# Gate projections, gate function and the last quarter of the output matrix moved from the projection stage into the scan stage of a four-image network

## The chip, the core and the metric

The kernel runs on one core of one Trainium2 chip. Five engines share the work: TensorE (PE in the profile), VectorE (DVE), ScalarE (ACT), GpSimd (POOL) and SyncE (SP), which issues the transfers. Each runs its own instruction list in order, and they meet only at semaphores. The metric is the device time of one execution in microseconds, the median of several runs; lower is better.

## What is computed

Four images of 128 channels and 32 by 32 points (1024 points, `L`) pass through four blocks, each added to its input: attention with four heads (L0), a binary convolution with a product term (L1), a ternary convolution (L2), and a state-space block (L3), each behind a group normalisation. The change lies in L3:

```python
xs = layernorm(x) * ln_g + ln_b
xz = xs @ W_in
xin, z = split(xz, 2)                     # 256 columns each
xin = silu(conv1d(xin) + conv_b)
dbl = xin @ W_x                           # 8 columns for dt, 16 of B, 16 of C
dt = softplus(dbl[:8] @ W_dt + b_dt)
h = exp(dt * A) * h + dt * B_t * x_t      # 16 states, step by step over 1024 points
y = einsum(h, C_t) + xin * D_skip
out = (y * silu(z)) @ W_out
```

`z` and its `silu` are needed only where `y` is multiplied by it, after half of the scan.

## The kernel before, in words

Every image goes through three stages. In stage A, attention, 32 units (8 chunks of 128 queries by 4 heads) run through a pipeline of slots: scores on PE (lines 789, 790), row maximum on DVE (1078), exponential on ACT (597), transposes on PE (808), copies on ACT (586), and for every fourth unit the sum over keys on PE (819) with a few small steps (832, 837, 1096, 1100, 1108). In stage G the image's other blocks are prepared: L1, L2, the normalisations, and of L3 all up to `dt` and `u = dt * xin`. Stage G of image i is woven into stage A of image i+1: the list `hops` in `build` names the steps of G in order, each with the number of slots after its predecessor, and every engine runs through the slots in `phases_ag`, first the attention part of the slot, then the hops that fall on it. Stage G of the last image has no attention beside it.

The third stage is the scan (`phase_b`), in 32 units `n`, from (half of the 256 channels, quad of four states, tile of 32 channels): 8 quads of four units. For a unit ACT makes two decays (line 672, one for each half of the points, in three PSUM buffers), DVE makes the input from B and `u` (line 1243), and runs two scans (line 1270), POOL multiplies the states by C (line 499, "weighting"), and PE sums over the states (line 948, three units behind) on top of the skip term (line 937), which it puts into the accumulators first. Of the fourth unit of each quad the input is made by POOL (line 492) from a copy of B that ACT takes out of PSUM at the third unit (line 678); POOL makes it ahead of its next weighting. PE spreads B for the next quad (line 924) once that copy is taken. Before the scan PE spreads C for all four quads over two pairs of PSUM banks (line 917, `spread_c`) and ACT copies each into `c_rep` (line 658, `take_c`).

Beside the scan of images 0 and 1 the attention of the image two further on is prepared ("prep"): sum, mean and variance on ACT, `xn` on DVE (line 1066), four projections on PE (756) that are cut into three parts each (ACT 569 and 573, DVE 1074, POOL 480), and stored and loaded back as stacks by SP. Tables with unit numbers (`act_prep`, `pe_prep`, `dve_prep`, `pool_prep`, from `FIRST_PREP`) say at which unit each engine does what. Beside the scan of image 2 the first part of stage G of image 3 runs in the same manner (`early_hops`, three unit numbers for PE, DVE, ACT). Image 3 scans alone.

In the projection hops `("in", c, m)` PE multiplies the normalised image by a quarter of `W_in` (line 889) and DVE copies the result out of PSUM (line 1175): c = 0, 1 into `pre` for the convolution (its taps are lines 1182 and 1185), c = 2, 3 into `gate`. The hop `silu` on ACT loads the table with Silu (line 638), does `xc` twice (638) and the gate once (640), and loads the table of exponential and logarithm again (641):

```python
if hop == "silu":
    for hf in range(DHALVES):
        step(act.activation(xc[:, hf, :], conv[:, hf, :], ACT.Silu, bias=...))
    step(act.activation(gate[:, :, :], gate[:, :, :], ACT.Silu))
    nc.scalar.preload_act_table_set(EXP_LOG_TABLES)
```

`gate` is read at two places: `gate_outputs(0)` (line 1254) after unit 16 and `gate_outputs(1)` after the last unit.

## Time and profile before

| | us |
|---|---|
| median of three runs (1069.69 to 1071.86) | 1069.95 |
| the profiled execution | 1070.3 |
| its span, first to last instruction | 1068.5 |
| PE busy in the span | 795.7 |
| DVE busy | 821.7 |
| ACT busy | 617.2 |
| POOL busy | 383.3 |

No engine is busy throughout. An average over the span says little here, since stages A with G and the scan have different limits; the stretches have to be read one by one. The page's chain that ended last reaches back only to the last microseconds, so that the stage limits have to be read from the waits of each engine. The granted TensorE clock moves between its two levels (0.50 is 1.2 GHz, 1.00 is 2.4 GHz); over the span its mean is 0.886.

### The profile page before, as it was taken

The page shows a single profiled execution, that of the slowest core. Times are in us where ns is not written, and L with a number is a line of the kernel's source. Part 1 is how long each engine was busy: PE and PEld are TensorE (multiplying, and loading weights), DVE is VectorE, ACT ScalarE, POOL GpSimd, SP SyncE. Part 2 cuts the span into 40 slices and gives each one's busy share as a digit, 9 for nine tenths or more (in the row PEclk, how much of TensorE's full clock was granted, in tenths as well). Part 3 has the DMA queues.
Part 4 walks back from the last instruction along what each step waited for, and adds up shares of the span by engine and source line. Part 5 has one row for each costly group of instructions (what it writes and reads, how often), then busy time and mean ns, then how long its engine had stood idle before and what let it go on. Part 6 is the DMA issues. An engine that isn't in the chain of part 4 may idle for free. (4 is left out here: it accounts for less than half of the span.)

```text
span 1068.5 us, 14242 instructions
## 1 busy us (share of the span) xinstructions
PE 795.7 (74%) x4792; PEld 370.2 (35%) x4792; DVE 821.7 (77%) x889; ACT 617.2 (58%) x981; POOL 383.3 (36%) x184
## 2 busy tenths in 40 slices
PE   3399948999667778898668778999757767636676
PEld 1167725655311214564411214655411212111111
DVE  1265526678899985697899995596899997789997
ACT  5199717778664534769754544768744443354442
POOL 2000000000388860000289870000176683038785
PEclk8599979999888899999888899999968789758888
DMA  6801160001720340000640170000540000063000
GB/s 239 188 28 35 38 141 1 2 2 41 279 96 30 92 96 22 2 1 1 256 158 30 43 145 20 1 2 1 202 192 1 0 0 20 0 252 141 1 0 20
DMA packets 28795, 75.30 MB, mean 70 GB/s; under 512 B 2736, under 2 KB 8880, under 8 KB 28464
## 3 DMA queue, kind: packets, MB, share of 16 engines
q1 hardware_dynamic: 28720, 74.35, 21.7%
q8 instruction: 41, 0.67, 0.3%
q14 instruction: 34, 0.28, 0.1%
HBM read 57.56 MB, written 16.78 MB: 70 GB/s over the span
## 5 line engine op out<-in xcount | busy, mean ns | idle before, releaser
L672 ACT ACTIVATE bank<-shared,minus_a 128x512 f32<-128x512 f32 x256 | 176.4, 691 | 197.0 <-DVE conv L1270 127.8
L948 PE MATMUL bank<-probs,par 128*32 128x512 f32 x512 | 229.0, 681 | 31.4 <-POOL probs L499 31.2
L499 POOL TENSOR_TENSOR probs<-conv,c_rep 128x1024 f32<-128x1024 f32 x84 | 197.9, 2359 | 104.3 <-DVE conv L1270 95.1
L1078 DVE TENSOR_REDUCE neg_max<-bank 128x1 f32<-128x1024 f32 x128 | 156.0, 1221 | 86.3 <-PE bank L790 85.6
L597 ACT ACTIVATE probs<-bank,neg_max 128x1024 f32<-128x1024 f32 x128 | 144.3, 1127 | 68.9 <-DVE neg_max L1078 66.9
L586 ACT ACTIVATE shared<-bank 128x512 f32<-128x512 f32 x256 | 139.3, 601 | 58.6 <-PE bank L808 58.1
L510 POOL TENSOR_TENSOR u<-dt,xc 128x1024 f32<-128x1024 f32 x4 | 10.8, 2695 | 438.7 <-DVE dt L1227 438.7
L808 PE MATMUL bank<-par,probs 128*128 128x128 f32 x1024 | 135.9, 276 | 10.0 <-ACT shared L586 9.6
L808 PEld LDWEIGHTS bank<-par,probs 128*128 128x128 f32 x1024 | 119.0, 142 | 40.9 <-ACT shared L586 9.7
L789 PE MATMUL bank<-shared 128*128 128x512 bf16 x256 | 99.7, 389 | 31.6 <-DMA shared<-parts_dram 26.6
L1243 DVE TENSOR_TENSOR t_buf<-shared,bank 128x1024 f32<-128x1024 f32 x96 | 114.9, 1197 | 3.7 <-DMA shared<-scan_dram 2.5
L1270 DVE TENSOR_TENSOR_SCAN conv<-bank,conv,t_buf 128x512 f32<-128x512 f32 x88 | 112.6, 1279 | 4.9
L948 PEld LDWEIGHTS bank<-probs,par 128*32 128x32 f32 x512 | 46.7, 118 | 195.6 <-issue 111.3
L1270 DVE TENSOR_TENSOR_SCAN conv<-bank,t_buf 128x512 f32<-128x512 f32 x88 | 106.4, 1209 | 3.1 <-issue 0.2
L790 PE MATMUL bank<-shared 128*128 128x512 bf16 x256 | 99.5, 389 | 0.0
L492 POOL TENSOR_TENSOR t_buf<-shared,b_copy 128x1024 f32<-128x1024 f32 x32 | 76.8, 2400 | 41.5 <-ACT b_copy L678 14.8
L924 PE MATMUL bank<-bc_parts,select 96*128 96x512 bf16 x64 | 24.0, 465 | 87.1 <-ACT b_copy L678 87.1
L499 POOL TENSOR_TENSOR probs<-pre,c_rep 128x1024 f32<-128x1024 f32 x40 | 80.4, 2009 | 8.0 <-DVE pre L1270 7.7
L819 PE MATMUL bank<-shared,v_t 128*32 128x128 f32 x2048 | 70.6, 277 | 0.0
L819 PEld LDWEIGHTS bank<-shared,v_t 128*32 128x32 f32 x2048 | 61.1, 111 | 7.1 <-issue 6.6
L1270 DVE TENSOR_TENSOR_SCAN pre<-bank,pre,t_buf 128x512 f32<-128x512 f32 x40 | 51.2, 1279 | 2.3
L789 PEld LDWEIGHTS bank<-shared 128*128 128x128 bf16 x256 | 26.9, 105 | 73.2 <-issue 34.0
(154 smaller groups left out, 931.4 us busy)
## 6 DMA issues: line engine op xcount, KB each, us to landing
shared<-scan_dram SPq DMA_DIRECT2D x64, 512.0 KB, 7.6
shared<-parts_dram SPq DMA_DIRECT2D x64, 256.0 KB, 7.7
parts_dram<-bc_work SPq DMA_DIRECT2D x16, 384.0 KB, 2.6
scan_dram<-dt SPq DMA_DIRECT2D x8, 512.0 KB, 4.6
scan_dram<-u SPq DMA_DIRECT2D x8, 512.0 KB, 5.0
shared<-raw_dram SPq DMA_DIRECT2D x1, 3392.0 KB, 13.6
x_in<-x_dram SPq DMA_DIRECT2D x4, 512.0 KB, 6.3
out_dram<-u SPq DMA_DIRECT2D x4, 512.0 KB, 2.6
```

The lines of the kernel that those rows point to most:

```text
L499: pool.tensor_tensor(weighted[:, n % 3, :], states[n % 3], c_rep[:, q, :], ALU.mult).then_inc(weighted_ready.sem, 1)
L586: act.activation(probs_t[:, c % 2, h, 4 * g:4 * g + 4, :].rearrange("p c n -> p (c n)"), turn[:, g, :], ACT.Copy).then_inc(turn_taken.sem, 1)
L597: act.activation(probs[:, s % 3, :], flat(scores[s % 2]), ACT.Exp, bias=neg_max[:, s:s + 1], accum_out=row_sum[:, s:s + 1]).then_inc(probs ...
L672: act.activation(decay[(2 * n + m) % 3], replica[:, hf, 0, t, m * HALF:(m + 1) * HALF], ACT.Exp, scale=minus_a[:, tile * QUADS + q:tile * ...
L789: pe.matmul(scores[s % 2][:, m, :], q_main[:, h, rows], k_main[:, h, keys], start=True, stop=False)
L790: last = pe.matmul(scores[s % 2][:, m, :], q_rest[:, h, rows], k_rest[:, h, keys], start=False, stop=True)
L808: last = pe.transpose(turn[:, g, k * 128:(k + 1) * 128], probs[:, v % 3, (4 * g + k) * 128:(4 * g + k + 1) * 128], ident)
L819: last = pe.matmul(heads_out[h * DH:(h + 1) * DH, 0:128], v_t[:, k, h * DH:(h + 1) * DH], probs_t[:, c % 2, h, k, :], start=(k == 0), stop ...
L948: last = pe.matmul(y_acc[m][t * 32:(t + 1) * 32, :], sum_states, weighted[:, n % 3, m * HALF:(m + 1) * HALF], start=False, stop=(q == QUAD ...
L1078: dve.tensor_reduce(neg_max[:, s:s + 1], flat(scores[s % 2]), AX.X, ALU.max, negate=True).then_inc(max_ready.sem, 1)
L1243: dve.tensor_tensor(db_u[:, n % 3, :], replica[:, hf, 1, t, :], flat(b_rep), ALU.mult).then_inc(input_ready.sem, 1)
L1270: dve.tensor_tensor_scan(state[:, cols], decay[(2 * n + m) % 3], db_u[:, n % 3, cols], 0.0 if m == 0 else state[:, HALF - 1:HALF], ALU.mul ...
```

## The change

The four hops that project `z` leave stage G; their matmuls (`L1000` in the new file) are done by PE in units 0 to 3 of the scan into the bank `prep`, each after ACT has copied the one before into `gate`, in units 1 to 4 (`L689`). PE spreads the last quad of C in units 4 and 5, one half of the points each (`L1008`), and ACT copies them in units 5 and 6 (`L693`), where there were one spread and one copy ahead of the scan. ACT does the gate's Silu in unit 9, with a table load ahead of it and one behind (`L696`, `L697`). The normalised image is written to the quarter of `c_rep` that the last quad of C fills later, so that it outlives the buffers that are used again. Since `prep` is taken until unit 6, all tables of the prep move back by two or three units (mean on ACT from unit 7 to 9, `xn` on DVE from 9 to 11, the last third part on POOL from 21 to 24), and the early hops of image 3 start at unit 7 and not at 1. One hop of the slot table moves: with fewer hops ahead of it `silu` falls on slot 20 and not 21, and all behind it one slot earlier.

The diff, cut to its core:

```diff
...
-            (("tap", 0, 1), 0), (("in", 1, 1), 1), (("tap", 0, 2), 0), (("in", 2, 0), 1), (("tap", 0, 3), 0),
-            (("tap", 1, 0), 0), (("in", 2, 1), 1), (("tap", 1, 1), 0), (("in", 3, 0), 2), (("tap", 1, 2), 0), (("in", 3, 1), 0),
+            (("tap", 0, 1), 0), (("in", 1, 1), 1), (("tap", 0, 2), 0), (("tap", 0, 3), 1),
+            (("tap", 1, 0), 0), (("tap", 1, 1), 1), (("tap", 1, 2), 1),
...
-        c_ready = steps("c_ready", range(QUADS))
-        c_taken = steps("c_taken", range(QUADS))
+        c_ready = steps("c_ready", range(QUADS - 1))
+        c_taken = steps("c_taken", range(QUADS - 1))
+        z_parts = [(c, m) for c in range(DHALVES) for m in range(2)]
+        z_pe = steps("z_pe", z_parts)
+        z_act = steps("z_act", [*z_parts, "silu"])
+        last_c_ready = steps("last_c_ready", range(2))
+        last_c_taken = steps("last_c_taken", range(2))
...
+        normed = c_rep[:, QUADS - 1, :]
...
-        FIRST_PREP = 5
-        cut_at = {half: FIRST_PREP + 4 + 3 * n for n, half in enumerate(halves)}
-        v_at = [FIRST_PREP + 4 + 3 * len(halves) + 3 * m for m in range(2)]
+        FIRST_PREP = 7
+        cut_at = {half: FIRST_PREP + 4 + 3 * n + int(n > 1) for n, half in enumerate(halves)}
+        v_at = [FIRST_PREP + 5 + 3 * len(halves) + 3 * m for m in range(2)]
...
-        early_hops = {"l1_mean": (1, 2, 4), "l1_products": (5, 5, 5), ("l1", 0): (6, 7, 7),
-                      ("l1", 1): (8, 9, 9), "l2_mean": (10, 11, 13), ("l2", 0): (14, 15, 15),
-                      ("l2", 1): (16, 17, 17), "mean": (18, 19, 21), "var": (22, 23, 24),
-                      "xs": (25, 25, 25), ("centred", 0): (26, 27, 29), ("centred", 1): (28, 28, 30),
-                      ("ln_var", 0): (30, 30, 31), ("ln_var", 1): (32, 31, 31)}
+        early_hops = {"l1_mean": (7, 8, 9), "l1_products": (9, 9, 9), ("l1", 0): (10, 11, 11),
+                      ("l1", 1): (11, 12, 12), "l2_mean": (13, 14, 15), ("l2", 0): (16, 17, 17),
+                      ("l2", 1): (18, 19, 19), "mean": (20, 21, 22), "var": (23, 24, 24),
+                      "xs": (25, 25, 25), ("centred", 0): (26, 27, 28), ("centred", 1): (28, 28, 29),
+                      ("ln_var", 0): (29, 30, 30), ("ln_var", 1): (30, 31, 31)}
...
-                        pool.wait_ge(c_taken.sem, c_taken.at(j, q))
+                        taken, name = (c_taken, q) if q < QUADS - 1 else (last_c_taken, 1)
+                        pool.wait_ge(taken.sem, taken.at(j, name))
...
-                    act.wait_ge(g_dve.sem, g_dve.at(j, ("in", 2 * DHALVES - 1, 1)))
-                    step(act.activation(gate[:, :, :], gate[:, :, :], ACT.Silu))
...
-                            act.wait_ge(c_taken.sem, c_taken.at(j, 3 if n == 1 else 2))
+                            act.wait_ge(c_taken.sem, c_taken.at(j, 2))
...
+                    if 1 <= n < 5:
+                        c, m = z_parts[n - 1]
+                        act.wait_ge(z_pe.sem, z_pe.at(j, (c, m)))
+                        act.activation(gate[:, c, m * HALF:(m + 1) * HALF], prep, ACT.Copy).then_inc(z_act.sem, 1)
+                    if 5 <= n < 7:
+                        m = n - 5
+                        act.wait_ge(last_c_ready.sem, last_c_ready.at(j, m))
+                        act.activation(c_rep[:, QUADS - 1, m * HALF:(m + 1) * HALF], prep, ACT.Copy).then_inc(last_c_taken.sem, 1)
+                    if n == 9:
+                        act.wait_ge(z_act.sem, z_act.at(j, z_parts[-1]))
+                        act.activation(gate[:, :, :], gate[:, :, :], ACT.Silu).then_inc(z_act.sem, 1)
+                        nc.scalar.preload_act_table_set(EXP_LOG_TABLES)
...
-                        take_c(i, {C_SLOT: (0, 1), C_SLOT + 1: (2, 3)}.get(s, ()))
+                        take_c(i, {C_SLOT: (0, 1), C_SLOT + 1: (2,)}.get(s, ()))
...
-                        pe.wait_ge(c_taken.sem, c_taken.at(j - 2, QUADS - 1))
+                        pe.wait_ge(last_c_taken.sem, last_c_taken.at(j - 2, 1))
...
-                        pe.wait_ge(c_taken.sem, c_taken.at(j - 1, QUADS - 1))
+                        pe.wait_ge(last_c_taken.sem, last_c_taken.at(j - 1, 1))
...
-                    step(pe.matmul(turns_bank(j, n), p("w_in")[:, c * C:(c + 1) * C], g_norm(j)[0][:, m * HALF:(m + 1) * HALF],
+                    step(pe.matmul(turns_bank(j, n), p("w_in")[:, c * C:(c + 1) * C], normed[:, m * HALF:(m + 1) * HALF],
-                        pe.wait_ge(g_dve.sem, g_dve.at(j, ("in", 2 * DHALVES - 1, 1) if m == 0 or is_last(j) else ("dbl", 0)))
+                        pe.wait_ge(g_dve.sem, g_dve.at(j, ("in", DHALVES - 1, 1) if m == 0 or is_last(j) else ("dbl", 0)))
...
+                    if n < 4:
+                        c, m = z_parts[n]
+                        if n == 0:
+                            pe.wait_ge(c_taken.sem, c_taken.at(j, 1))
+                        else:
+                            pe.wait_ge(z_act.sem, z_act.at(j, z_parts[n - 1]))
+                        pe.matmul(prep, p("w_in")[:, (DHALVES + c) * C:(DHALVES + c + 1) * C], normed[:, m * HALF:(m + 1) * HALF],
+                                  start=True, stop=True).then_inc(z_pe.sem, 1)
+                    if 4 <= n < 6:
+                        m = n - 4
+                        if m == 0:
+                            pe.wait_ge(z_act.sem, z_act.at(j, z_parts[-1]))
+                        else:
+                            pe.wait_ge(last_c_taken.sem, last_c_taken.at(j, 0))
+                        pe.matmul(prep, select[:, 2 * QUADS - 1, :], bc_parts[0:BC_ROWS, m * HALF:(m + 1) * HALF],
+                                  start=True, stop=True).then_inc(last_c_ready.sem, 1)
...
-                        spread_c(i, (2, 3))
+                        spread_c(i, (2,))
...
-                    step(dve.tensor_scalar(norm, centred, p("ln_g"), p("ln_b"), ALU.mult, ALU.add))
+                    step(dve.tensor_scalar(normed, centred, p("ln_g"), p("ln_b"), ALU.mult, ALU.add))
-                    dst = pre[:, c, TAPS - 1 + m * HALF:TAPS - 1 + (m + 1) * HALF] if c < DHALVES else gate[:, c - DHALVES, half(m)]
+                    dst = pre[:, c, TAPS - 1 + m * HALF:TAPS - 1 + (m + 1) * HALF]
...
+                        dve.wait_ge(z_act.sem, z_act.at(j, "silu"))
...
-                dve.wait_ge(c_taken.sem, c_taken.at(j, QUADS - 1))
+                dve.wait_ge(last_c_taken.sem, last_c_taken.at(j, 1))
...
```

PE in stage A of image 3 with stage G of image 2, around the first use of `xc` (`par,probs` are the transposes, `shared,v_t` the sum over keys, `xc,par` the projection `dbl`, `shared` alone the scores). Before:

```order
L808 MATMUL bank<-par,probs 128x128 x8
L819 MATMUL bank<-shared,v_t 32x128 x32
L832 MATMUL bank<-par,inv_rep 128x128
L897 MATMUL bank<-xc,par 104x512 x3
L789 MATMUL bank<-shared 128x512
```

and of the change:

```order
L827 MATMUL bank<-par,probs 128x128 x8
L916 MATMUL bank<-xc,par 104x512 x3
L808 MATMUL bank<-shared 128x512
...
L827 MATMUL bank<-par,probs 128x128 x8
L838 MATMUL bank<-shared,v_t 32x128 x32
L851 MATMUL bank<-par,inv_rep 128x128
L916 MATMUL bank<-xc,par 104x512
```

The sum over keys stood ahead of the three `dbl` matmuls, and stands behind them and another unit's scores and transposes now.

PE at the start of the scan of image 3 (`bc_parts,select` spreads C or B, `c_rep,par` projects `z`, `xc,skip_d` is the skip term, `probs,par` the sums over states). Before:

```order
L917 MATMUL bank<-bc_parts,select 128x512 x4
L924 MATMUL bank<-bc_parts,select 128x512 x2
L937 MATMUL bank<-xc,skip_d 128x512 x2
L948 MATMUL bank<-probs,par 32x512 x8
```

and of the change:

```order
L936 MATMUL bank<-bc_parts,select 128x512 x2
L1000 MATMUL bank<-c_rep,par 128x512 x3
L943 MATMUL bank<-bc_parts,select 128x512 x2
L1000 MATMUL bank<-c_rep,par 128x512
L956 MATMUL bank<-xc,skip_d 128x512 x2
L967 MATMUL bank<-probs,par 32x512 x2
L1008 MATMUL bank<-bc_parts,select 128x512
L967 MATMUL bank<-probs,par 32x512 x2
L1008 MATMUL bank<-bc_parts,select 128x512
```

The fourth projection now stands between the spread of B and the skip term, and the halves of C between the first sums over states.

ACT in the same scan, units 5 to 10 (`shared,minus_a` are decays). Before:

```order
L672 ACTIVATE bank<-shared,minus_a 128x512 x8
L678 ACTIVATE b_copy<-bank 128x1024
L672 ACTIVATE bank<-shared,minus_a 128x512 x8
L678 ACTIVATE b_copy<-bank 128x1024
```

and of the change:

```order
L693 ACTIVATE c_rep<-bank 128x512
L679 ACTIVATE bank<-shared,minus_a 128x512 x2
L685 ACTIVATE b_copy<-bank 128x1024
L693 ACTIVATE c_rep<-bank 128x512
L679 ACTIVATE bank<-shared,minus_a 128x512 x6
L696 ACT_TABLE_LOAD
L696 ACTIVATE gate<-gate 128x2048
L697 ACT_TABLE_LOAD
L679 ACTIVATE bank<-shared,minus_a 128x512 x2
L685 ACTIVATE b_copy<-bank 128x1024
```

Two table loads and the gate's Silu stand between the decays of unit 9 and those of unit 10, which the copy of B for POOL follows.

## Rows read from the trace of the kernel before

**Rows 1.** Windows view, two stretches: length, busy PE, PEld, DVE, ACT, POOL, clock, DMA.
```profile
163.60:279.60 116.00, 104.02 (x966) 66.17 (x966) 83.96 (x114) 89.58 (x151) 2.65 (x1) 0.99 0.11 38
...
950.30:1057.40 107.10, 71.98 (x144) 15.76 (x145) 103.26 (x89) 51.01 (x71) 85.75 (x39) 0.82 0.18 70
```

**Rows 2.** Groups by line: count, busy us, mean ns, idle before and its releasers.
```profile
L889 PE MATMUL bank<-t_buf,par 128*128 128x512 f32 x48 | 25.5, 613 | 5.6 <-DVE pre L1175 2.8 <-DVE gate L1175 2.7
...
L640 ACT ACTIVATE gate<-gate 128x2048 f32<-128x2048 f32 x4 | 7.6, 1894 | 0.0
```

**Rows 3.** Timeline of stage A of image 1: start, us, engine, idle before.
```profile
230.26 1.96 PE L819 MATMUL bank<-shared,v_t 128*32 128x128 f32 x64
230.40 1.28 ACT L638 ACT_TABLE_LOAD   x1
...
232.89 2.14 PE L897 MATMUL bank<-xc,par 128*104 128x512 f32 x4 [0.42 <-ACT xc L638]
```

**Rows 4.** Timeline of the last image's stage G, DVE and ACT.
```profile
911.27 0.68 DVE L1175 COPY gate<-bank 128x512 f32<-128x512 f32 x1
911.87 1.27 DVE L1185 SCALAR_TENSOR_TENSOR conv<-pre,par,conv 128x1024 f32<-128x1024 f32 x1
...
928.82 1.06 ACT L646 ACTIVATE pre<-conv 128x1024 f32<-128x1024 f32 x1 [5.35 <-DVE conv L1208]
...
949.02 1.22 DVE L1243 TENSOR_TENSOR t_buf<-shared,bank 128x1024 f32<-128x1024 f32 x1 [2.48 <-DMA shared<-scan_dram]
```

**Rows 5.** Timeline, start of image 0's scan, DVE.
```profile
278.29 1.21 DVE L1243 TENSOR_TENSOR t_buf<-shared,bank 128x1024 f32<-128x1024 f32 x1
...
279.56 1.22 DVE L1270 TENSOR_TENSOR_SCAN conv<-bank,t_buf 128x512 f32<-128x512 f32 x1
```

**Rows 6.** Timeline of image 3's scan, units 10 and 11, ACT, POOL, DVE.
```profile
980.67 0.69 ACT L672 ACTIVATE bank<-shared,minus_a 128x512 f32<-128x512 f32 x1 [1.61 <-DVE pre L1270]
981.78 0.69 ACT L672 ACTIVATE bank<-shared,minus_a 128x512 f32<-128x512 f32 x1 [0.42 <-DVE conv L1270]
982.89 1.02 ACT L678 ACTIVATE b_copy<-bank 128x1024 f32<-128x1024 f32 x1 [0.42 <-DVE t_buf L1243]
...
983.99 2.35 POOL L492 TENSOR_TENSOR t_buf<-shared,b_copy 128x1024 f32<-128x1024 f32 x1 [1.28 <-ACT b_copy L678]
...
986.48 1.20 DVE L1270 TENSOR_TENSOR_SCAN pre<-bank,t_buf 128x512 f32<-128x512 f32 x1
```

**Rows 7.** Timeline of the scans of images 0 and 2, ACT, DVE, POOL.
```profile
301.76 1.15 ACT L555 ACTIVATE pre<-x_in,a_small 128x1024 f32<-128x1024 f32 x1
...
313.09 0.79 DVE L1066 TENSOR_SCALAR pre<-x_in,a_small 128x1024 f32<-128x1024 f32 x1
...
320.36 1.22 DVE L1243 TENSOR_TENSOR t_buf<-shared,bank 128x1024 f32<-128x1024 f32 x1 [0.86 <-PE bank L924]
...
794.18 2.71 DVE L1138 TENSOR_TENSOR triple<-pair,padded 128x1024 bf16<-128x1024 bf16 x1
...
870.62 2.91 DVE L1157 TENSOR_SCALAR x_res<-x_in,g_small 128x1024 f32<-128x1024 f32 x1
...
870.64 2.34 POOL L492 TENSOR_TENSOR t_buf<-shared,b_copy 128x1024 f32<-128x1024 f32 x1 [0.93 <-ACT b_copy L678]
```

**Rows 8.** Timeline, start of image 0's scan, POOL.
```profile
293.70 2.36 POOL L499 TENSOR_TENSOR probs<-conv,c_rep 128x1024 f32<-128x1024 f32 x1 [0.64 <-PE bank L948]
296.62 2.36 POOL L499 TENSOR_TENSOR probs<-conv,c_rep 128x1024 f32<-128x1024 f32 x1 [0.56 <-DVE conv L1270]
```

**Rows 9.** Image 0's scan end: POOL, issues at 372.5 to 373 (last is landing), first score.
```profile
363.58 1.16 POOL L480 TENSOR_TENSOR bc_work<-pair,bc_work 128x512 bf16<-128x512 f32 x1
...
369.06 2.36 POOL L499 TENSOR_TENSOR probs<-conv,c_rep 128x1024 f32<-128x1024 f32 x1
...
shared<-parts_dram SPq DMA_DIRECT2D x2, 256.0 KB, 13.3
...
394.20 0.39 PE L789 MATMUL bank<-shared 128*128 128x512 bf16 x1
```

More of the change, by code:

```diff
@@ L235, in build @@
                      **{("centred", m): [("centred", m)] for m in range(2)}, **{("dbl", m, DHALVES - 1): [("dbl", m)] for m in range(2)},
-                     **{("in", c, m): [("in", c, m)] for c in range(2 * DHALVES) for m in range(2)},
+                     **{("in", c, m): [("in", c, m)] for c in range(DHALVES) for m in range(2)},
                      **{("tap", hf, k): [("tap", hf, k)] for hf in range(DHALVES) for k in range(TAPS)},
@@ L243, in build @@
                     *[("dbl", m, hf) for m in range(2) for hf in range(DHALVES)],
-                    *[("in", c, m) for c in range(2 * DHALVES) for m in range(2)],
+                    *[("in", c, m) for c in range(DHALVES) for m in range(2)],
                     *[("dt", hf, m) for hf in range(DHALVES) for m in range(2)]}
         ACT_STEPS = {"l1_mean": ["l1_sign"], "l2_mean": ["l2_sign"], "mean": ["square"], "var": ["log", "rstd"],
-                     ("ln_var", 0): [("ln_log", 0)], ("ln_var", 1): [("ln_log", 1), "ln_rstd"], "silu": [("xc", 0), ("xc", 1), "gate"],
+                     ("ln_var", 0): [("ln_log", 0)], ("ln_var", 1): [("ln_log", 1), "ln_rstd"], "silu": [("xc", 0), ("xc", 1)],
                      **{("centred", m): [("ln_square", m)] for m in range(2)},
```

## The prediction

> **What bounds the kernel now.** I first read the windows of each stage, then each stage's timeline for the engine waited on last. In attention with woven preparation (stages A and G, three times, image 0's stage G shown) PE is busy 104.02 of 116.00 us; in the scan DVE is, 103.26 of 107.10, and PE only 71.98 [rows 1]. So an edit in the first place is worth what it takes from PE's in-order list, and one in the scan costs what reaches DVE. The last image's stage G has no attention, and DVE's list leads there: its copy at 911.27 is followed by the next tap 0.60 later, with no idle noted [rows 4]. The scans start when DVE has made its input: 278.29 + 1.21 = 279.50, first scan at 279.56 [rows 5].
>
> In the scan the reader should follow one chain: ACT's copy of B lets POOL make an input, which DVE scans. In image 3 that copy ends at 982.89 + 1.02 = 983.91, POOL works 983.99 to 986.34, and the scan that reads it starts at 986.48 [rows 6]. Only 0.14 lies between, so whatever delays ACT just ahead of such a copy reaches DVE.
>
> **Term 1, stages A with G: -6.3.** A projection by W_in costs PE 1.06 (24 in these three stages, recorded as 48 passes, 25.5 us) [rows 2]. Four an image leave: -4.2. Four DVE copies and the gate's Silu (1.89 on ACT [rows 2]) leave too, but PE is the busier engine, so I count them at nothing; if PE ceased to lead, DVE with 83.96 and ACT with 89.58 of 116.00 [rows 1] still have room. Against that stands the new order. While ACT loads its table and makes `xc`, PE had a sum over keys to do: between 230.26 and 232.89 it idles just 0.42 [rows 3], so 2.63 - 0.42 = 2.2 of useful work filled the wait. Now the three `dbl` matmuls stand ahead of that sum; the wait is bare and the work comes behind it, +2.2. Net -2.1 each, three times -6.3. Bounds: 0 (other work was waiting anyhow) to -4.2 (the attention ahead of the silu hop is delayed less than it seems), each three times.
>
> **Term 2, last quad of C: 0.** One spread and half a copy less ahead of the scan do not move the input of [rows 5]; in image 3 the input waits 2.48 for a load that comes back from DRAM [rows 4]. Bounds 0 to -0.5 a scan. The halves reappear in units 4 to 6 on PE, which has 35 us to spare, and as ACT copies where the scan is still held by DVE.
>
> **Term 3, last stage G: -2.4.** Four DVE copies at a pitch of 0.60 [rows 4]; between -1.8 and -2.7 (the copy itself is 0.68). The Silu there lies ahead of an ACT wait of 5.35 for DVE [rows 4], so it is worth nothing.
>
> **Term 4, the gate's Silu in unit 9: +2.0 a scan.** Ahead of the copy of B stand a table load, the Silu and a load back: 1.28 [rows 3] + 1.89 [rows 2] + 1.28 = 4.45. ACT's room there is the idle time before the two decays and the copy: 1.61 + 0.42 + 0.42 = 2.45 [rows 6]. The excess 2.0 delays the copy, then POOL, then the scan at 986.48, less 0.1 of slack. DVE does not win it back, as it has no spare time later. Bounds 1.8 and 2.1 for image 3. Here the Trainium skill (page "ScalarE: Activation LUTs", section "What ACT_TABLE_LOAD costs") speaks against the change, with more than the row: a switch costs a drain of about 1.38 on top of a load of 1.28. It has a rival of its own below. The row shows the load alone: begun at 230.40, it is over at 231.68, and PE's wait for the first `xc` ends at 232.89 [rows 3], one 128x1024 activation (1.06 to 1.15 in [rows 4, 7]) later.
>
> **Term 5, scans of images 0 and 1: +8.3 for both.** The Silu as above, 2.0 each. The prep's mean (1.15 on ACT at 301.76 [rows 7], with small steps about 0.15) moves from unit 7 to unit 9, into the same excess: +1.3 each. It no longer delays PE's spread of B at the input that waited 0.86 in image 0 [rows 7]; I take back 0.86 there and half in image 1, -1.3 together. `xn` on DVE (0.79 at 313.09) moves to unit 11, where POOL, late by the Silu, works without pauses. DVE and POOL do not work at the same time in such operations: the same kind of DVE operation takes 2.91 beginning 0.02 ahead of POOL's 2.34 [rows 7]. So +0 to 2.1 each, taken at 1.5, since a POOL that is catching up leaves few openings. 4.0 + 2.6 - 1.3 + 3.0 = 8.3; bounds 4 and 10. The four copies of `z` and two of C (one 512-point half each, on ACT, in units 1 to 6) fall where ACT has waits of the kind of 0.42 to 1.61 [rows 6], and I cost them at nothing; without such waits each would cost its length.
>
> **Term 6, scan of image 2: +0.5.** The silu excess, 2.0, again. The early steps of image 3 start six units later: `triple`, stretched to 2.71 by POOL [rows 7], may come free (to the 0.79 of `xn`, which met no POOL: -1.9), and later steps crowd together, +0.4 (half of one such operation, an estimate). Bounds -1.5 and +3.0.
>
> **Term 7, scan starts: +0.1 each, +0.4.** Ahead of the skip term PE has four projections, each behind an ACT copy, so it comes later. POOL's weighting at 293.70 waits 0.64 for PE's sums, and at 296.62 it waits 0.56 for DVE [rows 8]: a delay of about 0.5 is absorbed by the second wait. Bounds 0 and 2.5 each, the latter two projections (2.1) and two half copies (1.0, by the copy of B in [rows 6]) less that 0.56.
>
> **Term 8, stacks: +0.3.** The last third part on POOL moves from unit 21 (363.58) to unit 24, behind the weighting at 369.06, whose end is 371.42: +7.8. The last load of the stacks was issued by 373 and lands 13.3 later, at 386.1; now at 393.9, against the first scores at 394.20 [rows 9]. Just enough; 0.3 for both images, bounds 0 and 2.
>
> Sum: -6.3 + 0 - 2.4 + 2.0 + 8.3 + 0.5 + 0.4 + 0.3 = +2.8, on the profiled execution's 1070.3: 1073.1. The median of the runs is 0.35 below that execution, so I forecast **1072.8**.
>
> **Rivals.**
> Faster, A with G gives its full worth: the hop fills with other attention work, -4.2 x 3 = -12.6 in place of -6.3, and `xn` finds openings (-3.0). 1072.8 - 9.3 = 1063.5. For it speaks PE's 104 of 116 busy; against it PE's 12 of idle time, which a shorter list can merely lengthen. 0.26.
> Even: the stages save the middle between term 1 and that, -9.4: 1072.8 - 3.1 = 1069.7. For and against it speaks the same idle time of PE, of which the trace does not tell whose wait a shorter list would uncover. 0.21.
> Slower at every scan start: the skip term comes 2.5 late behind four ACT copies, and POOL, which may run only three units ahead of the sums, stops; it feeds DVE's every fourth unit. It decides once the delay exceeds the 0.56 of [rows 8]; 4 x 2.5 less the 0.4 counted: 1082.4. Against it: 4.3 of projections in some 14 us between the first scan [rows 5] and that weighting. 0.12.
> Slower by a drain: two more table switches a scan each empty the engine, and the copy of B is later still; eight switches. That they cost beyond their 1.28 speaks against [rows 3], where nothing lies between load and `xc`. A price from a row would be the `xc` operation that empties out, 1.06 to 1.15 each: 8 x 1.1 = 8.8, so 1081.6. 0.03. The rule of the Trainium skill named under term 4 would make it 8 x 1.38 = 11 by its own figure, an estimate.
> That the change does not do what it says is excluded by the order: the Silu and both loads stand where it puts them.
>
> **How the numbers follow.** Forecast 0.38, rivals 0.26, 0.21, 0.12, 0.03. The range, 1062.5 to 1080.0, reaches to the faster rival and takes in the upper bounds of terms 5 and 6; it leaves out the two slower rivals and the farthest tail of the fast one, about 0.2. Cases of both signs hold much; the forecast's own range is 1069.5 to 1076.0. A measurement tells some 0.2%, 2.1 us. Faster by more than that: the fast rival and 0.06 of the even one, **0.32**. Within: 0.11 of the even one and 0.08 of the forecast, **0.19**. Slower: the rest, 0.30 + 0.04 + 0.15 = **0.49**.
>
> **What would show it.** Stages A with G near 114, with PE idle about 2.6 ahead of the first `dbl`; 112 would be the fast rival. The scan of image 3 near 109.2 in place of 107.10, with DVE idle about 2 for POOL's input some two units behind the Silu, and nowhere else; if ACT's copy of B comes on time, term 4 is wrong. The scans of images 0 and 1 some 4 longer, with a DVE `xn` stretched beside POOL. POOL idle for PE's sums around unit 4 by over 1 would be the third rival; a pause between load and Silu of over 1 the fourth. Last, a wait of PE for the stacks at the first scores of stages A. I am wrong if the scans do not grow, or if the stages A with G do not shrink.

## The result, and the profile after

The changed kernel takes 1099.28 us (median of 4 runs, 1093.40 to 1103.11), against 1070.60 of the kernel before on the same chip: a ratio of 1.0257, 95% interval 1.0225 to 1.0289. I forecast 1072.8, with a range up to 1080.0. The direction of the likeliest case was right, the size was not: 29 us and not 3.

The profiled execution has a span of 1099.2 (before 1068.5). Windows of the stages of the changed kernel: start and end, length, then busy time of PE, PEld, DVE, ACT, POOL (in brackets the number of instructions), the granted clock, DMA. They begin where the window of [rows 1] does, at the same step of the attention.

```profile
159.80:281.20 121.40, 106.63 (x958) 66.44 (x958) 80.96 (x110) 87.89 (x150) 2.64 (x1) 0.93 0.10 37
281.20:399.80 118.60, 77.39 (x180) 20.14 (x181) 108.33 (x94) 65.00 (x96) 90.56 (x43) 0.88 0.33 102
422.80:544.00 121.20, 106.58 (x958) 66.35 (x958) 80.84 (x108) 87.71 (x149) 2.64 (x1) 0.93 0.11 37
...
681.60:803.50 121.90, 106.33 (x958) 66.89 (x958) 80.91 (x109) 88.16 (x150) 2.74 (x1) 0.93 0.10 37
...
979.20:1088.10 108.90, 76.20 (x152) 16.89 (x153) 103.43 (x89) 57.90 (x79) 85.72 (x39) 0.85 0.17 67
```

The three stages A with G took 116.00 [rows 1], 114.30 and 116.20; they take 121.40, 121.20 and 121.90: +18.0, where I had -6.3. PE is busy 106.63 there with 8 passes of matmuls less, where it was busy 104.02 [rows 1], and the granted clock is 0.93 and not 0.99. So the work got less and took longer. The scans of images 0 and 1 went from 111.3 and 110.8 to 118.6 each: about +15, where I had 8.3. The scan of image 3 is 108.90, against 107.10 [rows 1], as forecast. The remainder of the 30.7 is small: the last image's stage G -2.1, the scan of image 2 -0.3, the start up to 163.6 ended 3.8 sooner (in the other kernels' profiles below at 161.1 to 164.2, so I read nothing from it), and the step from the first scan to the next stage is 1.9 longer (in experiment 2, where this step has not changed, it is longer by about as much, so I read nothing from that either).

Where the clock goes is seen in the timeline of stage A of image 1, around the silu hop, the place of [rows 3] (start, duration, engine, line; in brackets idle time before and its releaser).

```profile
219.69 1.04 PE L827 MATMUL bank<-par,probs 128*128 128x128 f32 x8
...
221.63 1.28 ACT L647 ACT_TABLE_LOAD   x1
...
222.92 2.19 ACT L647 ACTIVATE xc<-conv,par 128x1024 f32<-128x1024 f32 x2
224.12 3.74 PE L916 MATMUL bank<-xc,par 128*104 128x512 f32 x4 [3.40 <-ACT xc L647]
...
228.65 2.04 PE L916 MATMUL bank<-xc,par 128*104 128x512 f32 x2 [0.78 <-DVE bc_work L1223]
...
232.18 1.62 PE L827 MATMUL bank<-par,probs 128*128 128x128 f32 x8
```

and in windows of 2 us of the same stretch (the last three numbers are granted clock, DMA share, GB/s):

```profile
220.00:222.00 2.00, 0.73 (x7) 0.49 (x5) 1.97 (x5) 1.58 (x3) 0.00 (x0) 1.00 0.00 0
222.00:224.00 2.00, 0.00 (x0) 0.00 (x0) 1.44 (x2) 1.99 (x3) 0.00 (x0) 0.78 0.00 0
224.00:226.00 2.00, 1.88 (x3) 0.72 (x4) 0.00 (x0) 1.98 (x3) 0.00 (x0) 0.50 0.00 0
...
230.00:232.00 2.00, 2.00 (x5) 0.69 (x4) 0.00 (x0) 0.00 (x0) 0.00 (x0) 0.50 0.00 0
232.00:234.00 2.00, 2.00 (x21) 1.65 (x23) 1.22 (x1) 0.72 (x2) 0.00 (x0) 0.66 0.00 0
```

PE waits 3.40 for `xc`, where it waited 0.42 [rows 3]. Within this wait the granted clock falls from 1.00 (2.4 GHz) to 0.50 (1.2 GHz), and it stays there until about 233. The four `dbl` passes behind it take 3.74, against 2.14 [rows 3]. ACT and DVE are then idle, waiting for a slow PE. The same wait stands in the other two stages (3.40 and 3.49). In each of the three the clock falls a second time, about 10 us after it has risen, at the `dt` steps: here from 243 to 251. The kernel before has a fall there of 3 to 4 us, in two of its stages.

The scan of image 3, units 9 to 11:

```profile
1007.91 1.28 ACT L696 ACT_TABLE_LOAD   x1
...
1009.20 1.91 ACT L696 ACTIVATE gate<-gate 128x2048 f32<-128x2048 f32 x1
...
1011.13 1.28 ACT L697 ACT_TABLE_LOAD   x1
...
1012.42 1.30 ACT L679 ACTIVATE bank<-shared,minus_a 128x512 f32<-128x512 f32 x2
1013.15 1.22 DVE L1306 TENSOR_TENSOR_SCAN conv<-bank,t_buf 128x512 f32<-128x512 f32 x1 [0.26 <-ACT bank L679]
1013.66 1.00 ACT L685 ACTIVATE b_copy<-bank 128x1024 f32<-128x1024 f32 x1
...
1014.74 2.35 POOL L500 TENSOR_TENSOR t_buf<-shared,b_copy 128x1024 f32<-128x1024 f32 x1 [3.20 <-ACT b_copy L685]
...
1017.18 1.22 DVE L1306 TENSOR_TENSOR_SCAN pre<-bank,t_buf 128x512 f32<-128x512 f32 x1 [1.41 <-POOL t_buf L500]
```

It is the chain of [rows 6], late: the block (load, Silu, load back), decays, copy of B, POOL, scan. DVE loses 0.26 and 1.41, and the scan as a whole 1.8. Between load and Silu, and between the load back and the decays, nothing lies.

The scan of image 0 has the same and more:

```profile
317.53 1.22 DVE L1306 TENSOR_TENSOR_SCAN conv<-bank,t_buf 128x512 f32<-128x512 f32 x1 [1.68 <-ACT bank L679]
...
321.57 1.22 DVE L1306 TENSOR_TENSOR_SCAN pre<-bank,t_buf 128x512 f32<-128x512 f32 x1 [1.43 <-POOL t_buf L500]
...
324.47 2.08 DVE L1101 TENSOR_SCALAR pre<-x_in,a_small 128x1024 f32<-128x1024 f32 x1
...
341.40 1.16 POOL L488 TENSOR_TENSOR bc_work<-pair,bc_work 128x512 bf16<-128x512 f32 x1
...
342.51 2.35 POOL L508 TENSOR_TENSOR probs<-conv,c_rep 128x1024 f32<-128x1024 f32 x1
...
347.02 1.29 DVE L1290 TENSOR_TENSOR dt<-bank,gate 128x512 f32<-128x512 f32 x2 [1.77 <-PE bank L967]
```

Silu and the prep's mean together delay the decays (1.68) and POOL's input (1.43); `xn` takes 2.08, against 0.79 [rows 7]; the gate's outputs wait 1.77 for PE's sums, where before they waited 0.79:

```profile
339.82 1.29 DVE L1254 TENSOR_TENSOR dt<-bank,gate 128x512 f32<-128x512 f32 x2 [0.79 <-PE bank L948]
```

There is one more wait, at unit 7 (0.99 in this scan, for a decay). In the scan of image 1 it reads:

```profile
560.63 4.68 POOL L508 TENSOR_TENSOR probs<-conv,c_rep 128x1024 f32<-128x1024 f32 x2 [3.08 <-PE bank L967]
...
567.82 1.22 DVE L1306 TENSOR_TENSOR_SCAN conv<-bank,t_buf 128x512 f32<-128x512 f32 x1 [0.95 <-POOL t_buf L500]
```

POOL, held for PE's sums, is late with the input of unit 7.

### The profile page after: what moved, and what is told of

It reads as the page before. It is cut to its first block and busy times, and to the rows that moved or that the text cites. A ratio compares the mean times of both kernels' runs of the same rounds, so it can differ in the third digit from the quotient of the medians.

```text
span 1099.2 us, 14254 instructions
## 1 busy us (share of the span) xinstructions
PE 814.9 (74%) x4792; PEld 374.7 (34%) x4792; DVE 812.7 (74%) x873; ACT 634.5 (58%) x1009; POOL 381.4 (35%) x184
## 5 line engine op out<-in xcount | busy, mean ns | idle before, releaser
L827 PE MATMUL bank<-par,probs 128*128 128x128 f32 x1024 | 139.1, 281 | 12.4 <-ACT shared L595 12.0
L827 PEld LDWEIGHTS bank<-par,probs 128*128 128x128 f32 x1024 | 123.3, 146 | 45.0 <-issue 13.4
L808 PE MATMUL bank<-shared 128*128 128x512 bf16 x256 | 103.9, 406 | 32.5 <-DMA shared<-parts_dram 23.8
L1306 DVE TENSOR_TENSOR_SCAN conv<-bank,conv,t_buf 128x512 f32<-128x512 f32 x88 | 112.5, 1279 | 4.9
L809 PE MATMUL bank<-shared 128*128 128x512 bf16 x256 | 103.6, 405 | 0.0
```

Of the source, the lines that this page charges most:

```text
L808: pe.matmul(scores[s % 2][:, m, :], q_main[:, h, rows], k_main[:, h, keys], start=True, stop=False)
L809: last = pe.matmul(scores[s % 2][:, m, :], q_rest[:, h, rows], k_rest[:, h, keys], start=False, stop=True)
L827: last = pe.transpose(turn[:, g, k * 128:(k + 1) * 128], probs[:, v % 3, (4 * g + k) * 128:(4 * g + k + 1) * 128], ident)
L1306: dve.tensor_tensor_scan(state[:, cols], decay[(2 * n + m) % 3], db_u[:, n % 3, cols], 0.0 if m == 0 else state[:, HALF - 1:HALF], ALU.mul ...
```

## The experiments

Ratios are to the kernel before, in runs on the same chip. Lines of the kernels that are made from the changed one are those of the profile after. The scans of images 0, 1 and 3 are told as three numbers; before they were 111.3, 110.8 and 107.0, in the changed kernel 118.6, 118.6 and 108.9.

**1. The silu hop back at slot 21.**

```diff
-("silu", 0)
+("silu", 1)
```

> The changed kernel with the hop silu, and all hops behind it, one slot later again (slot 21, as before). Theory, bare wait: in the changed kernel PE waits 3.40 us for xc with nothing to do, the granted clock falls from 1.00 to 0.50, and the work behind that wait runs at half speed, which cost 5 to 8 us in each stage A with G. Then here the wait is filled by the sum over keys again, the clock stays at 1.00 in that place, the three stages take 112 to 115 us each and the run 1076 to 1084. Rival, load: PE has four projections less in each stage and is therefore short of work there, so that the clock falls wherever silu stands; then the stages stay at 117 or more and the run above 1092.

Measured: 1082.12 us, 1.0104 (1.0067 to 1.0141). Stages and the hop:

```profile
162.90:278.50 115.60, 102.55 (x958) 65.36 (x958) 81.25 (x110) 87.85 (x150) 2.65 (x1) 0.97 0.11 38
419.90:532.20 112.30, 99.30 (x958) 63.59 (x958) 81.11 (x110) 87.73 (x150) 2.65 (x1) 1.00 0.11 39
669.20:781.70 112.50, 98.89 (x958) 63.69 (x958) 81.05 (x109) 87.88 (x150) 2.75 (x1) 1.00 0.11 39
```

```profile
226.64 1.95 PE L838 MATMUL bank<-shared,v_t 128*32 128x128 f32 x64
...
230.32 2.14 PE L916 MATMUL bank<-xc,par 128*104 128x512 f32 x4 [1.47 <-ACT xc L647]
```

The sum over keys fills part of the wait again, 1.47 is left, the clock does not fall there, and the passes take 2.14. The stages sum to 340.4, 24 less than in the changed kernel, and 6.1 less than before. The median gives back 17 of the 29 us. The rival, that the missing load lowers the clock wherever the hop stands, falls. (In the first of the three the clock still falls for some 7 us at the later `dt` steps; the kernel before shows a shorter fall in the same place.)

**2. The kernel before, its silu hop at slot 20.**

```diff
-(("tap", 1, 3), 1), ("silu", 0)
+(("tap", 1, 3), 0), ("silu", 0)
```

> The kernel before with only one thing changed: two taps share a slot, so that the hop silu and all behind it fall one slot earlier, slot 20 as in the changed kernel; the projections of z stay in the stage. Theory, bare wait: the clock falls behind the wait for xc here too; stages A with G of 119 to 124 us in place of 114 to 116, the run 1080 to 1092. Rival, load: PE has all its projections, the clock stays, and the run is 1066 to 1074.

Measured: 1076.82 us, 1.0025 (0.9998 to 1.0052), so no difference that is certain; below what the theory expected, and above the range of its rival. Stages of 118.7, 117.0 and 115.6. PE at the hop:

```profile
228.17 1.04 PE L808 MATMUL bank<-par,probs 128*128 128x128 f32 x8
229.13 1.11 PE L897 MATMUL bank<-xc,par 128*104 128x512 f32 x2
```

There is no wait ahead of the first `dbl` (0.39 ahead of the second pair of passes). With the projections of `z` in its list PE comes to `dbl` only when `xc` is there. So the slot alone does not make the wait: it takes the slot and the shorter list, and the order as such costs at most 1.6 a stage on average (351.3 against 346.5 for the three, at clocks of 0.97 to 1.00).

**3. The gate's Silu in unit 10.**

```diff
-if n == 9:
+if n == 10:
```

> The changed kernel with the gate's Silu and its two table loads in unit 10, behind the copy of B, and not in unit 9 ahead of it. Theory, late copy: the block of 4.45 us cost 2 us because it stood ahead of the copy of B for POOL; behind it ACT has almost four units until the next such copy and its lead of three halves, so that the scan of image 3 is 107.0 to 107.3 (before 107.0, changed 108.9), the scans of images 0 and 1 lose 2 to 3.5 of their 7.4, and the run is 1089 to 1094. Rival, two loads stop ACT wherever they stand: the scan of image 3 stays at 108.5 to 109.5, by a decay that is late at unit 11 or 12 in place of POOL's input, and the run is within 2 us of the changed kernel.

Measured: 1092.91 us, 1.0187 (1.0146 to 1.0227); the scans 116.2, 117.0 and 110.9. The copy of B is on time now, but the scan of image 3 got worse, and the rival was right on why:

```profile
1003.37 1.28 ACT L696 ACT_TABLE_LOAD   x1
...
1008.61 1.22 DVE L1306 TENSOR_TENSOR_SCAN pre<-bank,t_buf 128x512 f32<-128x512 f32 x1 [2.62 <-ACT bank L679]
```

POOL has made the input of unit 11, so DVE runs from half to half without an input of its own, and ACT's lead of three halves is shorter than the block. The scans of images 0 and 1 gain all the same; probably since the mean, in unit 9, no longer adds to the block. The run is 6.4 below the changed kernel, but the three scans hold only 2.1 of that: in its profile the stages A with G, which the edit does not touch, took 117.0, 120.4 and 117.2 (experiment 7 shows why they can differ). What follows is that room has to be counted at the place: the lead in halves, and what DVE does between them.

**4. Useless work in the wait.**

```diff
+if m == 0 and not is_last(j):
+    for k in range(3):
+        pe.matmul(turns_bank(j, 0), p("w_in")[:, 0:C], normed[:, 0:HALF], start=True, stop=True)
```

> The changed kernel with three more matmuls on PE in each stage A with G, into a bank that the next matmul overwrites, right ahead of the first dbl: 3.2 us of work of no use where PE waits 3.40 for xc. Theory, bare wait: PE has no long idle time there, the clock stays at 1.00, and the run gets faster although PE does 9.5 us more: stages 113 to 117 and the run 1082 to 1090. Rival, load or order: the filler at best fits into the wait and changes nothing, 1096 to 1101, or comes on top, 1105 to 1110.

Measured: 1088.09 us, 1.0145 (1.0112 to 1.0177).

```profile
223.32 2.74 PE L917 MATMUL bank<-c_rep,par 128*128 128x512 f32 x6
226.88 2.15 PE L919 MATMUL bank<-xc,par 128*104 128x512 f32 x4 [0.82 <-ACT xc L647]
```

```profile
224.00:226.00 2.00, 2.00 (x5) 0.57 (x3) 2.00 (x2) 1.97 (x4) 0.00 (x0) 1.00 0.00 0
226.00:228.00 2.00, 1.18 (x4) 0.34 (x3) 0.19 (x1) 1.98 (x3) 0.00 (x0) 1.00 0.00 0
228.00:230.00 2.00, 1.22 (x3) 0.37 (x4) 0.69 (x1) 1.99 (x3) 0.00 (x0) 1.00 0.00 0
```

With 2.74 us more of work in each stage, and the order otherwise that of the changed kernel, the clock stays at 1.00, `dbl` takes 2.15 again, and the stages take 117.5, 114.2 and 116.2: 16.6 less in all. (The run gains 11.2: in its profile the start ended 2.7 later, and the scan of image 3 took 1.0 longer.) Of the loss in these stages most is therefore the clock and not the order. This is the test that separates the two.

**5. Slot 21, the gate's Silu in unit 8.** The edit of experiment 1, and:

```diff
-if n == 9:
+if n == 8:
```

> The first experiment (silu hop at slot 21) with the gate's Silu in unit 8, behind that unit's decays. Unit 10 was worse than unit 9 (2.62 us of wait for decays), as DVE has no input of its own to make between the halves there. Theory, room by place: after the decays of unit 8 ACT has 0.70 + 1.74 + 1.61 + 0.42 + 0.42 = 4.89 us of waits before the copy of B of unit 10, against a block of 4.45, and DVE makes two inputs between the next three halves: the scan of image 3 is 107.0 to 107.4, and those of images 0 and 1 lose 1.5 to 2.5 of 118; the run 1074 to 1079. Rival, the block costs about 2 wherever it stands: the scan of image 3 at 108.5 or more and the run within 2 us of the first experiment's 1082.1.

Measured: 1074.42 us, 1.0029 (1.0005 to 1.0052); the scans 115.5, 115.7 and 107.8. The scan of image 3 does not wait around units 8 to 12 any more. The 0.8 that it still has over 107.0 arise in unit 0: stage G of image 3 is shorter, and the second input of the scan then waits about 1 us for its load from DRAM.

**6. Sum, mean and second cut of the prep moved, Silu in unit 12.** The edit of experiment 1, `n == 12`, and:

```diff
-cut_at = {half: FIRST_PREP + 4 + 3 * n + int(n > 1) for n, half in enumerate(halves)}
+cut_at = {half: (11, 15, 18, 21)[n] for n, half in enumerate(halves)}
-act_prep = [("sum", FIRST_PREP), ("mean", FIRST_PREP + 2), ("var", FIRST_PREP + 4),
+act_prep = [("sum", 4), ("mean", 8), ("var", FIRST_PREP + 4),
```

> The first experiment with the gate's Silu in unit 12 (the same place in its quad as unit 8, away from the prep's mean), the prep's sum in unit 4 and mean in unit 8 on ACT, and the second cut from unit 14 to 15, so that POOL's low part of it falls behind the weighting on which the gate's outputs of unit 16 wait. Theory, coincidence: the 7 us by which the scans of images 0 and 1 are longer come from the sum (0.9), Silu with mean (3.0), xn beside a POOL that is late (0.5 to 1.0), the low part (1.0) and the last left part (1.3): scans of images 0 and 1 at 112 to 114, of image 3 at 107.0 to 107.4, the run 1064 to 1071. Rival, the shift of the prep by itself: 116 or more for these scans, and the run above 1074.

Measured: 1071.50 us, 1.0000 (0.9977 to 1.0023); the scans 114.5, 115.0 and 107.6. The low part that I moved was the wrong one: the wait of the gate's outputs is still 1.78.

**7. The changed kernel without the gate's Silu and its loads** (`z` itself is multiplied in).

> The changed kernel without the gate's Silu and its two table loads (z itself multiplies y; one value is copied in place of it). Stages A with G stay as in the changed kernel. Theory: the Silu is worth 1.8 to 2.0 in the scan of image 3, which comes to 107.0 to 107.3, and 2.0 to 3.5 in those of images 0 and 1, at 115 to 116.7, since the mean and xn then meet an ACT and a POOL on time; the run 1089 to 1095. Rival, the copies of z and of the last quad of C are what delays the scans: they stay within 1 us of the changed kernel.

Measured: 1085.41 us, 1.0169 (1.0108 to 1.0231); the scans 115.6, 115.0 and 107.9. In image 3 the 1.8 at units 10 and 11 are gone (another 0.85 came at unit 7: POOL waits 3.08 for PE's sums, and its input comes late); in images 0 and 1 the block, with the mean behind it, is worth 3.0 and 3.6.

The run gains 13.9 over the changed kernel, below what I expected, and the three scans hold only 7.6 of that. The stages A with G, which I expected to stay, took 121.2, 117.0 and 114.4 in this profile, 11.9 less together. PE waits 3.40, 3.40 and 3.49 for `xc` in them as in the changed kernel, but in the third the clock does not fall:

```profile
671.70:786.10 114.40, 98.89 (x958) 63.63 (x958) 80.89 (x109) 87.88 (x149) 2.73 (x1) 1.00 0.11 41
734.00:736.00 2.00, 0.00 (x0) 0.00 (x0) 1.38 (x2) 1.99 (x3) 0.00 (x0) 1.00 0.00 0
...
736.16 2.05 PE L915 MATMUL bank<-xc,par 128*104 128x512 f32 x4 [3.49 <-ACT xc L647]
```

So a wait of this length does not lower the clock every time, and part of the differences between runs that have it is whether and for how long the clock fell. This stage shows the bare wait without the clock: 114.4 is 1.9 more than with the hop at slot 21 (112.5), and 7.5 less than the same stage of the changed kernel (121.9).

**8. The kernel before with the late prep alone.**

```diff
-FIRST_PREP = 5
+FIRST_PREP = 7
-cut_at = {half: FIRST_PREP + 4 + 3 * n for n, half in enumerate(halves)}
-v_at = [FIRST_PREP + 4 + 3 * len(halves) + 3 * m for m in range(2)]
+cut_at = {half: FIRST_PREP + 4 + 3 * n + int(n > 1) for n, half in enumerate(halves)}
+v_at = [FIRST_PREP + 5 + 3 * len(halves) + 3 * m for m in range(2)]
```

> The kernel before with the prep's tables of the changed kernel alone (everything of the prep two or three units later), no other part of the change. Theory, coincidence: the prep costs by what it meets; without Silu and copies only POOL's low part ahead of the gate's outputs (1.0) and the last left part (0.6) remain: scans of images 0 and 1 at 112 to 114 (before 111.3 and 110.8), the run 1071 to 1077. Rival, the shift alone is the loss: 116 or more for each, the run above 1080.

Measured: 1077.62 us, 1.0061 (1.0039 to 1.0083), just above what I gave; the scans of images 0 and 1 both 114.1. In its scan of image 0:

```profile
314.92 4.65 POOL L499 TENSOR_TENSOR probs<-conv,c_rep 128x1024 f32<-128x1024 f32 x2
...
317.69 2.43 DVE L1066 TENSOR_SCALAR pre<-x_in,a_small 128x1024 f32<-128x1024 f32 x1
...
340.39 1.29 DVE L1254 TENSOR_TENSOR dt<-bank,gate 128x512 f32<-128x512 f32 x2 [1.68 <-PE bank L948]
```

There is no Silu in this scan, and POOL is not late; still `xn` starts beside the second of two weightings in a row, and ends at 320.12, 0.55 after that weighting is done. It is the unit that does it. A shift that adds no instruction costs 2.8 and 3.3 a scan.

**9. The prep where it was, as far as the copies allow.** Experiment 1, Silu in unit 12, and:

```diff
-cut_at = {half: FIRST_PREP + 4 + 3 * n + int(n > 1) for n, half in enumerate(halves)}
+cut_at = {half: 9 + 3 * n for n, half in enumerate(halves)}
-v_at = [FIRST_PREP + 5 + 3 * len(halves) + 3 * m for m in range(2)]
+v_at = [9 + 3 * len(halves) + 3 * m for m in range(2)]
-act_prep = [("sum", FIRST_PREP), ("mean", FIRST_PREP + 2), ("var", FIRST_PREP + 4),
+act_prep = [("sum", 4), ("mean", 8), ("var", 9),
-pe_prep = [("mean", FIRST_PREP), ("var", FIRST_PREP + 2),
+pe_prep = [("mean", 6), ("var", 8),
-dve_prep = [("xn", FIRST_PREP + 4),
+dve_prep = [("xn", 9),
```

> The first experiment (silu hop at slot 21) with the gate's Silu in unit 12 and the prep at the units of the kernel before where the copies of z and C leave room: cuts from unit 9, xn on DVE in unit 9 again, sum in unit 4, mean in unit 8 and its second step in 9 on ACT, on PE 6 and 8. Reading of the runs so far: xn in unit 11 takes 2.1 to 2.4 us beside POOL's two weightings in a row whether or not POOL is late (0.79 in unit 9 before), POOL's first low part in unit 14 stands ahead of the weighting on which the gate's outputs of unit 16 wait (wait 0.79 before, 1.68 to 1.78 since), and the last left part waits 0.64 for a low part. Theory, the units of the prep are what is left: scans of images 0 and 1 at 111 to 112.8, of image 3 at 107.0 to 107.9, stages A with G at 112.3 to 115.6, the run 1060 to 1067, faster than the kernel before. Rival, the copies of z and C themselves keep the scans long: 114 or more, and the run 1068 or more.

Measured: 1066.68 us (1063.10 to 1068.13, 7 runs), ratio 0.9947 (0.9926 to 0.9967). It is faster than both kernels, by 0.5% than the one before.

```profile
161.10:273.50 112.40, 99.32 (x958) 63.60 (x958) 81.19 (x110) 87.91 (x150) 2.66 (x1) 1.00 0.11 39
273.50:384.70 111.20, 79.64 (x180) 20.52 (x181) 106.76 (x94) 65.60 (x96) 90.88 (x43) 0.85 0.38 114
...
942.40:1050.10 107.70, 74.93 (x152) 17.15 (x153) 103.20 (x89) 58.25 (x79) 85.73 (x39) 0.84 0.19 71
```

```profile
307.22 0.79 DVE L1101 TENSOR_SCALAR pre<-x_in,a_small 128x1024 f32<-128x1024 f32 x1
...
333.47 1.29 DVE L1290 TENSOR_TENSOR dt<-bank,gate 128x512 f32<-128x512 f32 x2 [0.79 <-PE bank L967]
```

`xn` takes 0.79 and the gate's outputs wait 0.79, both as before; the scans of images 0 and 1 are 111.2 and 111.9 (before 111.3 and 110.8) although all copies, the last quad of C, and the Silu with its loads stand in them.

**10. The same with the silu hop at slot 20.**

> The same kernel as the last, with the silu hop back at slot 20, as in the changed kernel: all that the scans lost is given back, and only the place of this hop differs. Theory, bare wait: PE idles 3.4 us ahead of the first dbl, the clock falls to 0.50 in some or all of the three stages, and the run is 8 to 22 us slower than the last one. Rival: within 4 us of it.

Measured: 1087.37 us, 1.0136 (1.0099 to 1.0172). One slot of one hop costs 20.7 us between the two medians. The stages take 121.6, 120.4 and 121.7 at a clock of 0.93 to 0.94, and PE waits 3.40, 3.40 and 3.49 for `xc`.

```profile
161.60:283.20 121.60, 106.77 (x958) 66.70 (x958) 81.04 (x110) 87.98 (x150) 2.64 (x1) 0.93 0.10 36
```

## Why the prediction was wrong

**Term 1, -6.3, is the step that failed;** measured +18.0. The stages did not shrink, which the prediction named as a sign of being wrong. Three things were off in the term. What turned its sign is the clock. I wrote that "the wait is bare and the work comes behind it, +2.2": I priced the work behind the wait at the full clock. The profiles show that the clock fell at 11 of the 12 waits of 3.40 to 3.49 ahead of the first `dbl` (changed kernel, experiments 3, 7 and 10), at none of the 12 waits of 1.47 to 1.57 in the same place (experiments 1, 5, 6 and 9), and at none of the three of 0.82 in experiment 4, which takes the fall away, leaves the order, and gets 16.6 us back.

Second, the wait was taken as 2.6 and came to 3.40, as PE with a shorter list reaches the hop before ACT has even begun its load (221.63). Third, the removed projections were taken as worth 12.6. With the hop back at slot 21, where nothing is to be charged for the order, the three stages gain 6.1 in profile (7.6 in experiment 9); the second, in which the clock falls in neither kernel, went from 114.3 to 112.3, and not by 4.2. Part of the rest is a longer wait: PE waits 1.47 for `xc` there, 0.42 before. That 6.1 is near my net of 6.3 is chance. The charge for the order, 2.2 a stage, was about right: 1.9 in the one stage whose clock did not fall (experiment 7).

Of the rivals none was this one: the fast one assumed that the hop fills, and PE's idle time, "which a shorter list can merely lengthen", stood in the text against it without a price. The windows of before showed that the clock here follows PE's idle time, 0.99 on average in the stage where PE is busy and 0.82 in the scan where it is not [rows 1]; from these rows a bound above had to be taken. Why the clock stayed at one of the twelve waits, and what the second fall at the `dt` steps depends on, stays open.

The Trainium skill (page "TensorE: Matmul & The Clock Gate", section "Part 1: The HAM clock gate (the "warmup" mystery)") states that an idle array falls to 1.2 GHz and a busy one runs at 2.4. These traces agree, but for the one wait of 3.49 in experiment 7: 1.00 before the wait of 3.40, 0.50 behind it.

**Term 4, +2.0 for the Silu,** held in size and place: +1.8 (107.10 to 108.90), by the chain that I named: 1.41 of DVE's wait is for POOL's input, and 0.26, which I had not named, for a decay ahead of it. Experiments 3, 5, 6 and 9 show what it depends on: 2.6 of wait when the block stands behind the copy of B, nothing when it stands in unit 8 or 12.

**Term 5, +8.3 for images 0 and 1,** was too small: about 15. The block with the mean is 3.0 to 3.6 (I had 3.3). The shift of the prep is 2.8 to 3.3 by itself (experiment 8), where I had 1.5 for `xn` and took 0.4 to 0.9 back. For `xn` my reason was wrong: it is stretched by its unit, not by a POOL that is late. POOL's low part ahead of the weighting that the gate's outputs wait for, and DVE's last left part behind a low part, I had not looked for at all. By difference about 1 a scan is left. It agrees with DVE's wait at unit 7 (0.99 and 0.95), which neither the kernel before nor experiment 8 has: there ACT has the copies of C and the prep's sum ahead of a decay, and POOL, held for PE's sums, is late with its input. I took the copies as costing nothing. In experiment 9, where the sum has moved away from them, this wait is absent in image 0 and 0.60 in image 1.

**The smaller terms.** Last stage G: -2.1 (I had -2.4). Scan of image 2: -0.3 (I had +0.5). Stacks: the first scores come 3.52 and 3.41 us after the scans' ends, where they came 3.34 after both: +0.25 (I had +0.3). Term 7: POOL waits 3.10 for PE's sums before the weighting at 297.78, against 0.64 [rows 8], which is what I gave as the mark of the third rival. DVE does not stall at that place, and in the scan of image 3 it loses nothing by it later; the wait at unit 7 just told is where it reaches DVE, 0.95 in image 1 and, without any prep beside it, 0.85 in image 3 of experiment 7. So the third rival's chain is there, at up to 1 a scan and not 2.5. The fourth rival has no support: Silu begins 0.01 after its load, and a decay 0.01 after the load back. Where the Trainium skill (page "ScalarE: Activation LUTs", section "What ACT_TABLE_LOAD costs") adds a drain of about 1.38 to each switch, the loads in these traces take 1.28 and no more, and the measurement decides.

## What to carry to other kernels

Removing work from the engine that leads a stage can lengthen the stage: ask which wait the shorter list uncovers, and price the work behind a bare PE wait at the lower clock too, as a bound that may or may not come. An operation fits into a steady loop by place, not by the sum of idle time: count the lead that its engine has there and what the consumer does meanwhile. And a table of unit numbers that is shifted as a whole moves each entry to another partner; here that alone cost 3 us a scan. With the hop back at its slot, the Silu in unit 12 and three entries moved (experiment 6) the change broke even; putting the entries back to their old partners made it a gain of 0.5%.

## What the runs showed of the hardware

Filling a wait of PE with matmuls whose result nobody reads made the kernel 11 us faster (1099.28 to 1088.09): 2.74 us more of work in each of three stages, granted clock 1.00 in place of 0.50 behind it. Left bare, the same wait of 3.40 to 3.49 lowered the clock 11 times of 12, for some 3 to 10 us each.

A DVE operation with one input (`xn`) takes 0.79 when it starts 0.10 ahead of POOL's next operation, at 313.09 in the kernel before, and it is POOL's that is then stretched, to 2.90 from 2.35. When it starts beside a POOL multiplication that is already running, `xn` itself takes 2.08 to 2.43, and ends about 0.55 after that multiplication in both cases.
